# A sandwich layer (attention, then a gated Hadamard FFN): 42 output products moved into the last two heads, row tile 1 in other banks, variance of y from ScalarE's squares

**Trace summary.** How to read it: one execution, slowest core, us unless ns; L and a number is a source line. 1 busy time by engine, 2 the same in 40 slices (tenths; PEclk the granted TensorE clock), 3 DMA queues, 4 the chain that set the end, 5 groups by cost and what they waited for, 6 DMA issues and landing times.

```text
span 2831.6 us, 45787 instructions; the slowest of 8 cores (2818.3 to 2831.6 us)
## 1 busy us (share of the span) xinstructions
PE 2749.6 (97%) x14944; PEld 1429.4 (50%) x14944; DVE 1691.0 (60%) x2465; ACT 1095.4 (39%) x1654; POOL 69.6 (2%) x132
## 2 busy tenths in 40 slices
PE   6999999999999999999999899999999999999997
PEld 5566766766854444444344344444444444444443
DVE  5546456455356667666667656676665767443444
ACT  3322323222278888888933333323233321000003
POOL 0000000000000000000100000000000000000000
PEclk9999999999999999999999999999999999999998
DMA  8977787776433555332454645685654664735357
GB/s 210 228 152 174 161 187 201 223 181 188 130 95 90 122 115 117 77 88 81 138 149 149 122 79 97 120 160 100 116 119 86 138 138 150 177 84 119 75 130 271
DMA packets 75522, 392.12 MB, mean 138 GB/s; under 512 B 9376, under 2 KB 9376, under 8 KB 50080
## 3 DMA queue, kind: packets, MB, share of 16 engines
q0 software_dynamic: 19200, 178.79, 35.2%
q1 hardware_dynamic: 56096, 210.41, 22.9%
HBM read 462.51 MB, written 96.53 MB: 197 GB/s over the span
## 4 chain that ended last, share of the span: by engine, by line
PE 89%; DMA 6%; DVE 2%; issue 1%; ACT 1%; SPq 0%; DVEq 0%; ACTq 0%; POOLq 0%
PE ps L874 27%; PE ps L677 19%; PE ps L944 16%; PE ps L742 7%; PE ps L809 7%; PE ps L781 6%; PE ps L836 4%; DMA raw<-wkb 2%; DMA wk_bf<-raw 2%; DMA xe<-x_all 1%; PE ps L621 1%; PE ps L884 1%; ACT P L1107 1%; PE ps L641 1%; DVE sb_st L1228 1%
## 5 line engine op out<-in xcount | busy, mean ns | idle before, releaser
L1107 ACT ACTIVATE P<-ps 128x1024 bf16<-128x1024 f32 x512 | 518.2, 1027 | 89.3 <-PE ps L742 62.6
L874 PE MATMUL ps<-YB,uraw 128*128 128x512 bf16 x1488 | 331.3, 379 | 0.0
L809 PE MATMUL ps<-P,VB 128*128 128x512 bf16 x1024 | 301.7, 379 | 1.5 <-DVE Oun L1402 1.0
L1168 ACT COPY us<-ps 128x512 f32<-128x512 f32 x192 | 112.5, 587 | 445.9 <-PE ps L874 445.9
L1063 ACT COPY sc<-ps 128x256 f32<-128x256 f32 (+1 forms) x258 | 112.5, 437 | 424.5 <-PE ps L677 392.1
L1428 DVE TENSOR_TENSOR R<-P,P 128x1024 bf16<-128x1024 bf16 x256 | 176.3, 690 | 150.6 <-ACT P L1107 143.8
L1568 DVE TENSOR_TENSOR us<-ps,us 128x512 f32<-128x512 f32 x192 | 131.0, 689 | 208.7 <-ACT us L1168 112.5
L874 PE MATMUL ps<-YT,uS 128*128 128x512 bf16 x1024 | 232.8, 381 | 3.6 <-DVE YT L1488 3.6
L874 PEld LDWEIGHTS ps<-YB,uraw 128*128 128x128 bf16 x1488 | 145.6, 98 | 175.6
L742 PE MATMUL ps<-QT,km 128*128 128x512 bf16 x768 | 228.0, 379 | 5.5 <-ACT P L1107 4.2
L944 PE MATMUL ps<-comb,hs 128*128 128x512 bf16 x896 | 223.6, 379 | 0.4 <-DVE us L1568 0.4
(11 more groups left out here) (167 smaller groups left out, 3876.9 us busy)
## 6 DMA issues: line engine op xcount, KB each, us to landing
uraw<-w POOLq DMA_DIRECT2D x31, 2048.0 KB, 16.1
xf<-x_all SPq DMA_DIRECT2D x28, 1024.0 KB, 10.3
draw<-w2b POOLq DMA_DIRECT2D x13, 2048.0 KB, 14.4
raw<-wvb POOLq DMA_DIRECT2D x11, 2048.0 KB, 17.4
vd<-stg SPq DMA_DIRECT2D x16, 1024.0 KB, 17.1
VB<-vd SPq DMA_DIRECT2D x16, 1024.0 KB, 9.6
raw<-wkb POOLq DMA_DIRECT2D x6, 2048.0 KB, 19.7
kd<-stg SPq DMA_DIRECT2D x12, 1024.0 KB, 12.9
```

What stands on the lines that cost most here:

```text
L809: last = e.matmul(bank(4 + hh), VB[h % 2][:, t * 128:(t + 1) * 128], P[m % 4][:, hh * 512:(hh + 1) * 512], start=(t == 0), stop=(t == TAU ...
L874: last = e.matmul(bank(b), left, token_part(p, YB, YT, kj, 0, 512), start=(p in ("P1", "P2", "P7") and kj == 0), stop=(kj == 7), skip_grou ...
L1107: e.activation(P[m % 4][:, :], ps[m % 2][:, :], AF.Exp, bias=EXP_SHIFT, scale=EXP_SCALE).then_inc(s_exp, 1)
```

**Timings so far.**

| what | value |
|---|---|
| time, median of 3 runs (lowest to highest) | 2834.94 us (2833.58 to 2836.76) |
| the profiled execution's own time | 2833.52 us |
| its span on the slowest core (core 1) | 2831.6 us |
| spans of all cores | 2818.3 to 2831.6 us |
| TensorE busy (matmul) | 2749.6 us, 97% of the span |
| VectorE busy | 1691.0 us, 60% |
| ScalarE busy | 1095.4 us, 39% |
| share of the ending chain that is TensorE's | 89% |
| heads: first and last exponential start | 797.0 and 1430.9 us |
| output products: first and last start | 1432.5 and 1554.9 us |
| mean granted TensorE clock, core 1 | 0.991 |

**Task.**

```python
def _layernorm(x, axis=-1, eps=1e-5):
    m = jnp.mean(x, axis=axis, keepdims=True)
    v = jnp.var(x, axis=axis, keepdims=True)
    return (x - m) / jnp.sqrt(v + eps)

# attn: q, k, v = x @ wq.T + bq, ...; 16 heads of 128 over 4096 keys, softmax, then
#       attn @ wo.T + bo
# ffn:  up_gate = x @ W1.T; up_lin = x @ W3.T          (8192 hidden)
#       out = fwht(silu(up_gate) * up_lin) @ W2.T
x = x + _layernorm(attn(_layernorm(x)))      # here called y
x = x + _layernorm(ffn(_layernorm(x)))
```

**Patch.** TensorE does 42 of the 64 products of row tile 0 within heads 14 and 15, one in a step, from step 18 of head 14 on: 9, 14 and 14 products of chunks 0 to 2 (bank 6, each chunk's part evicted with the bias into `begun` by VectorE) and 5 of chunk 3, which stay in bank 6. After the heads it does what is left of row tile 0 and the first 15 heads' products of row tile 1, in banks 3, 4, 5 and 7, before it waits for head 15's norm. The sum of y comes from an accumulating output of the instruction that makes y, and its variance from ScalarE's `Square` with an accumulating output, in place of VectorE's second statistics. VectorE evicts the next row tile's chunks in halves between the steps of a row's norms, with a third row buffer. At the start of the FFN VectorE's sums are in another order, and the last row tile is normed and turned in two halves. The weights `Wo` are loaded earlier. Long runs of removed lines, which stand in the kernel above, are cut.

```diff
-    ar = [at(f"ar{i}", D, F32, 160 + 8 * i) for i in range(2)]
+    ar = [at(f"ar{i}", D, F32, a) for i, a in enumerate((160, 136, 168))]
+    ROWBUF = (0, 1, 2, 0, 1, 2, 0, 2)
+    begun = at("begun", 3 * 512, F32, 120)
...
+    BEGUN = (9, 14, 14, 5)
+    BEGUN_AT = {}
+    for c, t0 in enumerate((18, 27, 43, 59)):
+        for k in range(BEGUN[c]):
+            BEGUN_AT[divmod(t0 + k, TAU)] = (c, k)
+    ROW_BANKS = [(0, 1, 2, 6), (3, 4, 5, 7)] + [(0, 1, 2, 3)] * 6
+    TURN_AT = {(3, 1): 0, (3, 3): 1, (4, 2): 2, (5, 1): 3, (6, 1): 4, (7, 1): 5}
...
-                e.dma_start(out=bo[:, :], in_=brow[0:1, :].partition_broadcast(128)).then_inc(s_bo, 16)
                 for c in range(4):
+                    if c == 1:
+                        e.dma_start(out=bo[:, :], in_=brow[0:1, :].partition_broadcast(128)).then_inc(s_bo, 16)
                     for z in range(4):
-                        e.wait_ge(s_sc, TAU * 14 + 4 * (4 * c + z))
+                        e.wait_ge(s_sc, TAU * 14 + (0, 6, 20, 34)[c] + (3 * z if c else z))
                         e.dma_start(out=Wo[:, c * 8192 + z * 2048:c * 8192 + (z + 1) * 2048],
                                     in_=wo_bf[c, :, z * 2048:(z + 1) * 2048]).then_inc(s_wo[c], 16)
...
+                def output_part(i, c, b, heads, first, last):
+                    for k in heads:
+                        x = e.matmul(bank(b), attnT[:, k * SP + i * 128:k * SP + (i + 1) * 128],
+                                     Wo[:, c * 8192 + k * 512:c * 8192 + (k + 1) * 512], start=(k == first), stop=(k == last))
+                    return x
+                def begun_part(c, k):
+                    if k == 0:
+                        e.wait_ge(s_wo[c], 16 * 4)
+                        if c == 0:
+                            e.wait_ge(s_bc, 4 * NB)
+                            e.wait_ge(s_nrm, NB - 1)
+                        else:
+                            e.wait_ge(s_owe, c)
+                    if k == NB - 1:
+                        e.wait_ge(s_nrm, NB)
+                    x = output_part(0, c, 6, [k], 0, BEGUN[c] - 1 if c < 3 else NH - 1)
+                    if c < 3 and k == BEGUN[c] - 1:
+                        x.then_inc(s_ow, 1)
...
+                    elif (h - NB, t) in BEGUN_AT:
+                        begun_part(*BEGUN_AT[h - NB, t])
...
                 def y_transposes(i):
-                    e.wait_ge(s_yn, i + 1)
...
+                    if i < 7:
+                        e.wait_ge(s_yn, i + 1)
+                        transposes(i, yn, s_ytp, s_ytev)
+                        return
+                    for jb in range(4):
+                        if jb == 0:
+                            e.wait_ge(s_y7, 1)
+                        if jb == 2:
+                            e.wait_ge(s_yn, 8)
+                        e.wait_ge(s_ytev, 4 * (i - 1) + jb + 1)
+                        for u in range(4):
+                            j = 4 * jb + u
+                            last = e.matmul(bank(4 + jb)[:, u * 128:(u + 1) * 128], yn[:, j * 128:(j + 1) * 128],
+                                            sb_ident[:, :], start=(u == 0), stop=(u == 3))
+                        last.then_inc(s_ytp, 1)
+                e.wait_ge(s_nrm, NH - 1)
+                for c in range(3):
+                    output_part(0, c, c, range(BEGUN[c], NH - 1), BEGUN[c], NH - 1)
+                output_part(0, 3, 6, range(BEGUN[3], NH - 1), 0, NH - 1)
+                output_part(1, 0, 3, range(12), 0, NH - 1)
+                row_sums(NH - 1)
+                output_part(1, 0, 3, range(12, NH - 1), 0, NH - 1)
+                e.wait_ge(s_oe, NH)
+                output_part(1, 1, 4, range(NH - 1), 0, NH - 1)
+                e.wait_ge(s_oa, NH)
+                output_part(1, 2, 5, range(NH - 1), 0, NH - 1)
+                e.wait_ge(s_rc, NH)
+                output_part(1, 3, 7, range(NH - 1), 0, NH - 1)
+                e.wait_ge(s_nrm, NH)
+                for i in range(2):
+                    for c in range(4):
+                        output_part(i, c, ROW_BANKS[i][c], [NH - 1], 0 if (i, c) not in ((0, 0), (0, 1), (0, 2)) else -1, NH - 1).then_inc(s_om, 1)
+                for i in range(2, 8):
+                    for c in range(4):
+                        if (i, c) in TURN_AT:
+                            if (i, c) == (3, 1):
+                                e.wait_ge(s_oev, 8)
+                            y_transposes(TURN_AT[i, c])
+                        e.wait_ge(s_oev, 4 * (i - 1) + c + 1 if i > 2 else (1, 2, 3, 5)[c])
+                        output_part(i, c, c, range(NH), 0, NH - 1).then_inc(s_om, 1)
...
-                        e.wait_ge(s_fT, 16)
+                        e.wait_ge(s_lT, 8)
...
                     if i >= 1:
                         turned(i - 1, YB, i - 1, s_ytp, s_ytev)
-                    root(n2)
-                    e.wait_ge(s_nmr, i + 1)
+                    b = (n2 % 2) * 32
                     if i >= 1:
                         e.wait_ge(s_ytp, 4 * i)
-                    b = (n2 % 2) * 32
-                    e.activation(yn[:, :], ar[i % 2][:, :], AF.Identity, bias=sb_st[:, b + 28:b + 29],
-                                 scale=sb_st[:, b + 27:b + 28]).then_inc(s_yn, 1)
+                    e.wait_ge(s_var, n2 + 1)
+                    e.activation(yn[:, :], ar[ROWBUF[i]][:, :], AF.Square, bias=sb_st[:, b + 24:b + 25],
+                                 accum_out=sb_st[:, b + 25:b + 26]).then_inc(s_sq, 1)
+                    e.wait_ge(s_sq, i + 1)
+                    e.activation(sb_st[:, b + 26:b + 27], sb_st[:, b + 25:b + 26], AF.Sqrt, bias=EPS, scale=1.0 / D).then_inc(s_std, 1)
+                    e.wait_ge(s_nmr, i + 1)
+                    for lo, hi in ((0, D),) if i < 7 else ((0, D // 2), (D // 2, D)):
+                        e.activation(yn[:, lo:hi], ar[ROWBUF[i]][:, lo:hi], AF.Identity, bias=sb_st[:, b + 28:b + 29],
+                                     scale=sb_st[:, b + 27:b + 28]).then_inc(s_yn if hi == D else s_y7, 1)
...
+                def begun_out(c):
+                    if c == 0:
+                        e.wait_ge(s_bo, 16)
+                        e.wait_ge(s_pj, 7 * NB)
+                    e.wait_ge(s_ow, c + 1)
+                    e.tensor_tensor(begun[:, c * 512:(c + 1) * 512], bank(6), bo[:, c * 512:(c + 1) * 512], ALU.add).then_inc(s_owe, 1)
...
+                        if (h, i) in ((14, 12), (15, 4), (15, 12)):
+                            begun_out({(14, 12): 0, (15, 4): 1, (15, 12): 2}[h, i])
...
-                    for c in range(4):
...
+                    e.tensor_tensor(b12, b22, b12, ALU.subtract).then_inc(s_lT, 1)
+                    e.tensor_tensor(t[2], b21, t[1], ALU.subtract).then_inc(s_lT, 1)
...
+                def row_in(i, chunks):
+                    a, st = ar[ROWBUF[i]], (i % 2) * 24
+                    before = [z for z in range(i) if ROWBUF[z] == ROWBUF[i]]
+                    if before and chunks[0] == 0:
+                        e.wait_ge(s_yst[ROWBUF[i]], 16 * len(before))
+                        e.wait_ge(s_yn, before[-1] + 1)
+                    for c in chunks:
+                        e.wait_ge(s_om, 4 * i + c + 1)
+                        bias = begun if i == 0 and c < 3 else bo
+                        e.tensor_tensor(a[:, c * 512:(c + 1) * 512], bank(ROW_BANKS[i][c]), bias[:, c * 512:(c + 1) * 512], ALU.add).then_inc(s_oev, 1)
+                        if c >= 1:
+                            e.wait_ge(s_oev, 4 * i + c)
+                            e.bn_stats(sb_es[:, st + (c - 1) * 6:st + c * 6], a[:, (c - 1) * 512:c * 512])
+                    if chunks[-1] == 3:
+                        e.wait_ge(s_oev, 4 * i + 4)
+                        ordered(e.bn_stats(sb_es[:, st + 18:st + 24], a[:, 1536:2048]))
+                def row_sum(i):
+                    n1, n2 = 32 + 2 * i, 33 + 2 * i
+                    a, st, b, b2 = ar[ROWBUF[i]], (i % 2) * 24, (n1 % 2) * 32, (n2 % 2) * 32
+                    e.bn_aggr(sb_st[:, b + 24:b + 26], sb_es[:, st:st + 24]).then_inc(s_var, 1)
+                    inverse(n1)
+                    e.wait_ge(s_xo, 16 * (i + 1))
+                    e.scalar_tensor_tensor(a[:, :], a[:, :], sb_st[:, b + 27:b + 28], xo[:, :], ALU.mult, ALU.add,
+                                           accum_out=sb_st[:, b2 + 23:b2 + 24]).then_inc(s_y, 1)
+                    e.tensor_scalar(sb_sh[:, i:i + 1], sb_st[:, b + 24:b + 25], sb_st[:, b + 27:b + 28], 1.0, ALU.mult, ALU.mult)
+                    e.wait_ge(s_y, i + 1)
+                    e.tensor_scalar(sb_st[:, b2 + 24:b2 + 25], sb_st[:, b2 + 23:b2 + 24], -1.0 / D, 1.0, ALU.mult, ALU.mult).then_inc(s_var, 1)
+                def row_shift(i):
+                    n2 = 33 + 2 * i
+                    b2 = (n2 % 2) * 32
+                    inverse(n2)
+                    e.tensor_scalar(sb_st[:, b2 + 28:b2 + 29], sb_st[:, b2 + 24:b2 + 25], sb_st[:, b2 + 27:b2 + 28], 1.0,
```

(58 more changed lines are left out.)

**Predicted.** TensorE was taken to set the time, except in the last two heads, where ScalarE does. 9.1 + 3.2 + 2.8 + 3.0 - 2.5 - 1.5 = 14.1 us off 2834.9 gave 2821.0 us, range 2815.5 to 2828.0.

**Outcome.** The kernel needs nearly the same time, 0.44% less.

| | before | after |
|---|---|---|
| median time beside it | 2836.15 us | 2822.4 us |
| ratio of the times, 95% interval | | 0.9956 (0.9945 to 0.9967) |
| the profiled execution's own time | 2833.52 us | 2818.21 us |
| its span on the slowest core | 2831.6 us (core 1) | 2816.7 us (core 7) |
| spans of all cores | 2818.3 to 2831.6 us | 2809.9 to 2816.7 us |

The ratio is worth 12.5 us (9.4 to 15.6). Executions in which one die ran at a lower granted clock and took some per cent longer (one of the six of each kernel here) are left out of every ratio. The time lies 1.4 us above the predicted 2821.0 and inside the range.

What follows compares the result with a forecast made beforehand.

Steps and rivals of the forecast that it cites:

- 42 products leave the stage, 9.1 us: Output stage behind the heads, bounded by TensorE: 42 products of 0.216 us each leave it, a gain of 9.1 us.
- Row tile 1 gives TensorE 45 more products, 9.7 us, while the norm comes back, so the wait closes: While head 15's norm returns: 45 more products (9.7 us) fill TensorE, so its idle 3.18 us before 1449.24 closes.
- Five products a step instead of four stretch heads 14 and 15 by 2.5 us: Heads 14 and 15: five products make 1.08 us a step against 1.02, so 42 steps stretch by 2.5 us.
- The wait of 3.18 us closes, and the halved clock behind it with its 2.8 us: TensorE at head 15's norm: the 3.18 us wait goes, and with it the lowered clock after it, about 2.8 us.
- 1.5 us of new idling ahead of row tile 3, for VectorE: Third row tile after the wait: VectorE needs an estimated 7 us, TensorE asks after some 6; about 1.5 us new idling.
- Halves of the last norm save 1.2 us, the opening 3 in all: Start of the FFN: norm and turn in halves save about 1.2 us; with the reordered sums, 3 us in all.
- The fear that the second block's weights would gate next: Start of the FFN: the second block's weights may be the next to gate, so only 3 us was taken.
- The way to a slower kernel: Engines coupling badly: 0.3 us lost in each of 64 steps (19 us), a new row 3 wait halving the clock (3 us): 2843.

**Why the prediction was nearly right, point by point.**

**The main cause** of the 12.5 us measured (0.9956, 0.9945 to 0.9967) is that TensorE, which sets the time, has 42 products of 0.216 us less to do behind the heads, and now has 60 products of row tile 1 to do while head 15's norm travels through HBM. Neither brings much alone. With the 42 products woven but row tile 1 left behind the norm the kernel took 0.9999 of the time before (0.9987 to 1.001), since TensorE idled 8.9 to 10.7 us for the norm instead of 2.1 to 4.2. With row tile 1 early but no woven products it took 0.9982 (0.9969 to 0.9995). Against a kernel with neither, the weave alone cost 1.4 us, row tile 1 alone brought 2.8 and both brought 8.2 (medians over the cores of the time from head 14 to the first FFN product with streamed weights: 222.7, 224.1, 219.9 and 214.5 us; 226.1 in the kernel before). With the old order of sums and the last norm in one piece the start of the FFN took 2.4 us more than in the changed kernel. Four parts were not taken back by themselves: the third row buffer, the evictions in halves, the later turns of row tiles 0 to 5 and the earlier loads of `Wo`. With them kept and both main parts gone, the stretch from the last exponential to the last output product took 121.9 us against 123.0 before, so by themselves they bring 1 us or less there, half of it a shorter wait for the norm; what they add beside the main parts is not shown.

- *42 products leave the stage, 9.1 us.* Right: with the weave taken out the stretch from the last exponential to the last output product grew from 110.8 to 119.8 us. The prediction counted this gain apart from the filled wait; the runs showed that it exists only because the wait is filled by other work.
- *Row tile 1 gives TensorE 45 more products, 9.7 us, while the norm comes back, so the wait closes.* It closed, but the count is wrong. The 42 woven products used to stand ahead of that wait: 60 products stood there, and now 18 of row tile 0 and 60 of row tile 1 do, so 18 more, 3.9 us. TensorE comes to the first product that needs the norm 18.9 us after the last exponential, and the norm was there after 17.3 to 18.0 us. Before, the cores waited 2.1 to 4.2 us, so 3.9 us would not have been enough on every core of that execution: that no core waits is in part luck.
- *Five products a step instead of four stretch heads 14 and 15 by 2.5 us.* Right in kind, too small: 3.2 us, 0.7 in head 14 with 14 woven products and 2.5 in head 15 with 28. A step of five takes 1.08 us in the trace, as was reckoned; what was wrong is the step that it replaces. 1.02 is about what one exponential lasts (1.027 us in the mean), but the next one starts before it ends: undisturbed steps of the kernel before took 0.92 and 1.05 us by turns, 0.98 in the mean. Two lines of ScalarE in head 15, before (core 7) and after (core 7), 8 exponentials in 7.84 us and 9 in 9.66:

```profile
1397.09 7.84 ACT L1107 ACTIVATE P<-ps 128x1024 bf16<-128x1024 f32 x8 [0.79 <-PE ps L809]
```
```profile
1411.83 9.66 ACT L1162 ACTIVATE P<-ps 128x1024 bf16<-128x1024 f32 x9 [0.44 <-PE ps L762]
```

So 42 steps stretch by 0.1 us each, an estimated 4 us from these rows, and pauses that stood there before took up the rest: the step at the change of heads, with 0.48 us of idling, went from 1.51 to 1.08 us.
- *The wait of 3.18 us closes, and the halved clock behind it with its 2.8 us.* Both are gone, and this is the step that failed in size. The 6.0 us were core 1's, and on core 1 they are right: 124.0 - 110.8 - 9.1 + 1.85 = 5.95 us. Over the eight cores the wait was 2.1 to 4.2 us, and on three of them the clock stayed at 1.00. The median core saved 12.2 us between last exponential and last output product; less 9.1 for the products and with the new 1.85 us added back that leaves 5.0 us, not 6.0.
- *1.5 us of new idling ahead of row tile 3, for VectorE.* It is 1.85 us, the same on all cores: on core 7 VectorE evicted the bank at 1467.05 us, TensorE had come to it at 1466.0. Between y of row tile 0 and that eviction stand four others with their statistics and a shift, not six; they took 6.6 us, near the estimate of 7. VectorE had lost 1.75 us just before, waiting for ScalarE, which loaded the table of its root function for 1.28 us; the kernel before has that load too, where TensorE did not wait for it.
- *Halves of the last norm save 1.2 us, the opening 3 in all.* From the end of y to the first turn of row tile 7 it was 6.4 us and is 5.1; the opening, from the last output product to the first product with streamed weights, shrank by 2.9 us. The fear that the second block's weights would gate next was not borne out: no wait for them shows.
- *The sum.* 14.1 us were forecast; the stretches give 11.6 in the median, the times 12.5. Four terms were too favourable: 1.0 us (wait and clock), 0.7 (stretch of the heads), 0.35 (row tile 3) and 0.1 (opening).
- *What it did not price.* It took the move of y's variance to ScalarE as having no term of its own, and only said that VectorE is late. With the statistics back on VectorE the kernel lost 5.9 us: 4.3 with the waits at the first rows and 2.0 at the start of the FFN. VectorE is off the path in the steady rows and on it where rows bunch up, which the early row tile 1 brings about: in the two kernels without it no wait for an eviction shows on any core.
- *The way to a slower kernel* (0.3 us lost in each of 64 steps, and a halved clock after the new wait) did not come: the steps lost 3.2 us in all, and after the 1.85 us the clock stayed full, the stretch from the last exponential to the last output product being 110.8 us on every core.

**What to carry to other kernels.**

Work taken out of a stage is gained only if the wait that it sat beside is filled by something else: ask of every moved product what the engine will do at the moment it used to run. Here moving the products alone lost 1.4 us, filling the wait alone brought 2.8, and both brought 8.2. Count what stands ahead of the wait after both moves: it was 18 products more, not 60, and the wait closed with 0.9 to 1.6 us to spare. When two tiles are finished at once to fill a wait, price the engine that empties them from there on, since work of it that was free becomes the next wait. And read a wait on all cores before it goes into a sum: the slowest core's was 1 us more than the median's with what followed it.

**What the runs showed of the hardware.**

The halved clock after a wait of TensorE does not go by the length of the wait alone. In the kernel before, the waits for head 15's norm were, by core, 2.5, 3.2, 4.2, 3.7, 3.1, 4.0, 2.1 and 2.3 us, and the granted clock in the 3 us from about the first product on was 1.00, 0.50, 0.68, 0.50, 1.00, 0.50, 0.67 and 1.00. Core 4 (3.1 us, no drop) and core 6 (2.1 us, a drop), one line each of the stretches of the kernel before (us; busy us and instructions of PE, PEld, DVE, ACT and POOL; granted clock; DMA share; GB/s):

```profile
1441.70:1444.70 3.00, 2.70 (x13) 1.05 (x13) 2.60 (x5) 0.00 (x0) 0.53 (x1) 1.00 0.63 87
```
```profile
1436.50:1439.50 3.00, 2.70 (x9) 0.93 (x8) 2.65 (x5) 0.00 (x0) 0.53 (x1) 0.67 0.36 44
```

Core 4 ran at 2.4 GHz throughout, a product started every 0.216 us; core 6's 0.67 is a mixture of 2.4 and 1.2 GHz, with a product every 0.43 us at first. The Trainium skill, page "TensorE: Matmul & The Clock Gate", section "What's actually happening", says of the slow matmuls at the start of a kernel that their number varies from run to run of one kernel; behind a wait in mid-kernel the like shows here among the cores of one execution, with three of eight spared. In the kernel with neither woven products nor an early row tile 1 a wait of 2.2 us brought a drop on core 0 (0.57 in the next 3 us) and one of 2.6 us none on core 6 (1.00). What the drop costs can be read from the stretch between the last exponential and the last output product, less the wait: in the kernel before 118.3 us on the three spared cores and 119.9 to 120.8 on the other five, so 1.6 to 2.5 us. No wait of 1.85 us brought a drop on any of the 24 cores of the three kernels that have it, the changed one, the one without woven products and the one with the old start of the FFN (output stretches within 0.1 us of each other in each kernel).

An accumulating output is cheap: 0.08 us on VectorE and 0.19 us on ScalarE beside instructions of 2.35 and 2.00 us over 128x2048 float32, where four statistics over as much data took 2.47 us. The Trainium skill, page "VectorE: DVE Perf Modes", section "Two Vector instructions with no wait between them", says that an op that also writes out its accumulator is two instructions; the trace agrees, with a line of its own for VectorE's `DVE_READ_ACCUMULATOR`, and ScalarE shows the like (`ACTIVATION_READ_ACCUMULATOR`).
